# Layer 2's weights loaded and halved one piece a pass, over five passes of layer 1 instead of three

### What does this kernel compute?

```python
e = stack of tbl_f[ids[:, f]]                       # (512, 39, 32)
for i in range(3):                                  # hidden = x at first
    z = einsum('bmd,bnd->bmnd', x, hidden).reshape(B, -1, D)
    cur = relu(einsum('bcd,co->bod', z, Ws[i]) + bs[i][None, :, None])   # 200 outputs
    if i != 2:
        hidden, direct = cur[:, :100, :], cur[:, 100:, :]
    else:
        direct = cur
    finals.append(direct)
z = sum(concatenate(finals, axis=1), axis=-1)
h = concatenate([z, dense_ctx], axis=1)
h = maximum(h @ W_top1 + b_top1, 0.0)
h = maximum(h @ W_top2 + b_top2, 0.0)
y = h @ W_top3
```

### What does the change do?

Layer 2 has five pieces, numbered 0 to 4. Before, pieces 0 and 1 are loaded behind the loads of pass 13 and halved behind its third and fifth unit, pieces 2 and 3 so in pass 14, and piece 4 in pass 15. After, piece n belongs to pass 11 + n: it is loaded behind that pass's loads and halved behind its third unit. So pieces 0 and 1 move two and one passes forward (to 11 and 12), piece 2 from pass 14 to 13, piece 3 stays in pass 14 but goes from the fifth unit to the third, and piece 4 stays where it was.

```diff
-W2_PASSES = [PASS_OF[1, CHUNKS - 3], PASS_OF[1, CHUNKS - 2], PASS_OF[1, CHUNKS - 1]]
-SPLIT_BEHIND |= {FIRST_UNIT[W2_PASSES[n // 2]] + 2 + 2 * (n % 2): FIRST_PIECE[2] + n for n in range(LAYER_PIECES)}
+W2_PASSES = [PASS_OF[1, CHUNKS - LAYER_PIECES + n] for n in range(LAYER_PIECES)]
+SPLIT_BEHIND |= {FIRST_UNIT[p] + 2: FIRST_PIECE[2] + n for n, p in enumerate(W2_PASSES)}
...
-W2_BEHIND = {W2_PASSES[0]: (0, 1), W2_PASSES[1]: (2, 3), W2_PASSES[2]: (4,)}
+W2_BEHIND = {p: (n,) for n, p in enumerate(W2_PASSES)}
```

### What does the profiler show before the change?

The page is one execution under the profiler, slowest core; times in us unless marked ns, Lnnn a source line. Parts: engine busy times, 40 slices in busy tenths (PEclk is TensorE's granted clock), DMA queues, the critical chain, the costliest instruction groups (busy, mean ns, idle before and its releaser), DMA issues.

```text
span 403.4 us, 5888 instructions; the slowest of 8 cores (399.1 to 403.4 us)
## 1 busy us (share of the span) xinstructions
PE 356.5 (88%) x2356; PEld 352.5 (87%) x2356; DVE 343.0 (85%) x234; ACT 218.1 (54%) x510; POOL 25.3 (6%) x29
## 2 busy tenths in 40 slices
PE   0055899689999999999998999999999999999982
PEld 0045899589999999999998999999999999999981
DVE  1233998899999999999999999999999999999720
ACT  1011558283656374738484736676675757566610
POOL 3775000000000000000000000000000000000000
PEclk9996699769999999999999999999999999999995
DMA  4458789987947457888848283989466473910000
GB/s 141 91 137 233 207 249 245 221 216 207 219 117 200 148 133 181 225 207 214 211 122 213 69 208 92 231 211 214 135 143 163 110 190 81 230 42 0 2 0 0
DMA packets 24067, 63.12 MB, mean 156 GB/s; under 512 B 7399, under 2 KB 12939, under 8 KB 23937
## 3 DMA queue, kind: packets, MB, share of 16 engines
q1 hardware_dynamic: 20725, 59.70, 58.5%
q10 hardware_dynamic: 2548, 2.74, 2.4%
q0 software_dynamic: 768, 0.32, 0.9%
HBM read 60.58 MB, written 2.17 MB: 156 GB/s over the span
## 4 chain that ended last, share of the span: by engine, by line
PE 67%; DVE 11%; DMA 10%; SPq 5%; issue 4%; POOL 1%; ACT 0%; DVEq 0%; ACTq 0%
PE mix L662 64%; DVE z L582 5%; DMA x_rows<-gathered 4%; DVE z_lo L596 4%; DMA hidden<-hidden_rows 4%; PE mix L677 2%; SPq L322 2%; DVE w_split L549 1%; SPq L288 1%; SPq L314 1%; DMA all_ids<-ids 1%; PE mix L708 1%; DMA gathered<-table,table_rows 1%; POOL gathered L421 1%; DVE copied L602 0%
## 5 line engine op out<-in xcount | busy, mean ns | idle before, releaser
L662 PE MATMUL mix<-w_split,z_hi 126*128 126x400 f32 (+2 forms) x1104 | 226.0, 355 | 24.7 <-issue 23.3
L662 PEld LDWEIGHTS mix<-w_split,z_hi 126*128 126x128 f32 (+2 forms) x1104 | 201.6, 194 | 25.2 <-issue 23.2
L443 ACT ACTIVATE z_hi<-z 126x1792 fp32r<-126x1792 f32 (+5 forms) x91 | 136.7, 1503 | 108.5 <-DVE z L582 101.1
L596 DVE TENSOR_TENSOR z_lo<-z,z_hi 126x1792 fp32r<-126x1792 f32 (+5 forms) x91 | 161.0, 1770 | 0.2 <-issue 0.2
L582 DVE TENSOR_TENSOR z<-fields,hidden 126x1792 f32<-126x1792 f32 (+3 forms) x81 | 144.6, 1785 | 10.0 <-PE mix L662 7.0
L662 PEld LDWEIGHTS mix<-w_split,z_lo 126*128 126x128 f32 (+2 forms) x1104 | 140.6, 197 | 12.0 <-DVE z_lo L596 8.0
L662 PE MATMUL mix<-w_split,z_lo 126*128 126x200 f32 (+2 forms) x1104 | 141.6, 279 | 9.2 <-DVE z_lo L596 5.6
L488 ACT ACTIVATE mix<-mix,bias 100x32 f32<-100x32 f32 x176 | 44.7, 255 | 0.0
L450 ACT ACTIVATE copied<-mix 128x400 f32<-128x400 f32 x24 | 12.1, 505 | 47.9 <-PE mix L662 32.2
L488 ACT ACTIVATION_READ_ACCUMULATOR mix<-mix,bias 100x1 f32 x176 | 35.9, 204 | 0.0
L582 DVE TENSOR_TENSOR z<-pairs,x_own 117x1792 f32<-117x1792 f32 (+2 forms) x10 | 16.5, 1647 | 14.2 <-DMA pairs<-x_rows 14.2
(11 more groups left out here) (21 smaller groups left out, 16.6 us busy)
## 6 DMA issues: line engine op xcount, KB each, us to landing
fields<-x_rows SPq DMA_DIRECT2D x16, 882.0 KB
fields<-x_rows SPq DMA_DIRECT2D x16, 756.0 KB
fields<-x_rows SPq DMA_DIRECT2D x16, 640.0 KB, 13.2
pairs<-x_rows SPq DMA_DIRECT2D x6, 819.0 KB
hidden<-hidden_rows SPq DMA_DIRECT2D x16, 252.0 KB
w_raw<-w SPq DMA_DIRECT2D x4, 689.1 KB
w_raw<-w SPq DMA_DIRECT2D x4, 590.6 KB
hidden<-hidden_rows SPq DMA_DIRECT2D x16, 128.0 KB, 11.0
```

Source lines behind the costliest of these rows:

```text
L443: act.activation(z_hi[k % Z_SLOTS][area(k)], z[k % Z_SLOTS][area(k)], ACT.Copy).then_inc(hi_made, 1)
L596: dve.tensor_tensor(z_lo[k % Z_SLOTS][area(k)], z[k % Z_SLOTS][area(k)], z_hi[k % Z_SLOTS][area(k)].bitcast(F32), ALU.subtract).then_inc(l ...
L662: mm = pe.matmul(place[:, b, 0:len(halves) * MIX], part[k % Z_SLOTS][rows, i, P * b:P * (b + 1)], w[layer][rows, halves[0]:halves[-1] + 1, ...
```

### What were the times without the change?

| | |
|---|---|
| time, median of 3 executions | 410.01 us (406.7, 410.01, 430.26) |
| profiled execution: time, span of the slowest core | 405.25 us, 403.4 us |
| spans of the 8 cores | 399.1 to 403.4 us |
| PE busy (matmuls) | 356.5 us, 88% |
| DVE busy | 343.0 us, 85% |
| ACT busy | 218.1 us, 54% |
| chain that ended last | PE 67%, DVE 11%, DMA 10% |

### Faster or slower?

Run time went down by 0.5%.

| | before | after |
|---|---|---|
| median of 22 executions each | 406.56 us | 404.74 us |
| ratio after / before | | 0.995, 95% interval 0.9931 to 0.9968 |
| profiled execution: time, span of the slowest core | 405.25, 403.4 us | 404.72, 402.9 us |
| DVE busy | 343.0 us | 342.4 us |
| chain: PE, DVE | 67%, 11% | 72%, 7% |

The change gains 0.5%, about 2.0 us (0.995 of 406.56; 1.3 to 2.8 by the interval). The ratio leaves out the few executions in which one die ran at a lower granted clock. With 22 executions the time before is 406.56 us, not the 410.01 of the first three.

A forecast was written before the change was run, and what follows sets the result against it. TensorE's passes of 18.67 us were taken to pace layer 1's end, with VectorE nearly level. The loss there falls from 2.5 to 1.1 us, a gain of about 1.4; from 410.01 measured it took 407.5 us, range 403.5 to 411.

The forecast's parts named there:

- The loss before: Layer 1's last five passes, kernel before: 95.89 us against 93.35 at TensorE's pace of 18.67 us, so about 2.5 us lost.
- The spare time in a pass: VectorE in layer 1's last passes: busy 19.24 of 20 us, so about 0.71 us to spare in a pass.
- The halvings' time: VectorE's five halvings of layer 2's weights: 5 x 1.349 = 6.75 us.
- The lead: VectorE ahead of TensorE in layer 1's last passes: absorbs some 2.1 us of the halvings left after the spare time.
- the ceiling: Most the change could gain in layer 1's last five passes: 2.5 us, against an expected gain of about 1.4 us.
- The earlier loads: Loads moved to earlier passes, no wait expected; at worst VectorE waits for DMA, about +8 us; slower by over 2%: 0.03.
- The absolute time: Whole kernel after the change: 407.5 us, range 403.5 to 411, taken from the measured 410.01 us.

### Why was the prediction right, and which terms were mis-sized?

**The cause is VectorE's time, and spreading its five subtractions over five passes gains 1.9 us.** The prediction said that TensorE paces layer 1 while VectorE has a little spare time in each pass; that two halvings in a pass use it up and more; and that a piece a pass lets more of the spare time meet them. With VectorE's subtractions for layer 2's weights left out, the loads unchanged and ScalarE's work raised, every pass took 18.65 us on TensorE and the kernel 402.61 us against 405.39. With the loads spread as after and the halvings left where they were, three of the passes together took 58.35 us, as in the kernel before, where the change makes them 56.5, and the ratio was 0.9988 (0.9963 to 1.0013). So the halvings' places made the gain and the loads did not.

**The loss before was right.** The last five passes of layer 1 were said to lose 2.5 us against TensorE's pace. They lose 2.59 (95.89 us, where five undisturbed passes of 18.66 take 93.30), and the loss is gone when the subtractions are.

**The spare time in a pass was taken too small.** The prediction took 0.71 us, from VectorE's 19.24 busy us in a window of 20, scaled to a pass. It is 0.96. The timeline of VectorE in the changed kernel (start us, us, instruction, and in brackets the idle time before it) has a pass with no halving and no wait between two adds for the turn (L602), and a wait for TensorE in the pass behind it:

```profile
105.78 0.57 DVE L602 TENSOR_TENSOR copied<-mix,copied 128x400 f32<-128x400 f32 x1
106.26 2.02 DVE L582 TENSOR_TENSOR z<-fields,hidden 126x1792 f32<-126x1792 f32 x1
108.20 1.75 DVE L596 TENSOR_TENSOR z_lo<-z,z_hi 126x1536 fp32r<-126x1536 f32 x1
109.86 1.75 DVE L582 TENSOR_TENSOR z<-fields,hidden 126x1536 f32<-126x1536 f32 x1
...
123.48 0.57 DVE L602 TENSOR_TENSOR copied<-mix,copied 128x400 f32<-128x400 f32 x1
...
132.58 1.75 DVE L596 TENSOR_TENSOR z_lo<-z,z_hi 126x1536 fp32r<-126x1536 f32 x1
134.62 2.03 DVE L582 TENSOR_TENSOR z<-fields,hidden 126x1792 f32<-126x1792 f32 x1 [0.29 <-PE mix L662]
```

A pass of VectorE takes 123.48 - 105.78 = 17.70 us; TensorE's takes 18.66; the difference is 0.96. Two things hid the rest. The window of 20 us, 130 to 150 us of the kernel before, held the waits of one pass alone (at 134.74 and 138.27 us; the next one is at 153.40), so its 0.76 idle us were those of a pass and were not to be scaled down. And busy time hides some 0.2 us, because listed durations overlap in a filled stretch: the instruction of 2.02 us is followed by the next after 1.94, that of 1.75 us at 108.20 after 1.66. At a wait the same tail has nothing to overlap with and counts as busy: behind the 1.75 us from 132.58 the next could have started near 134.24 and started at 134.62, 0.38 us late, of which the trace shows 0.29 as idle. A pass has two such waits. The Trainium skill, Perfetto Trace Analysis, section Optimizing Scalar/DVE Operations, puts VectorE's access overhead on SBUF at some 60 ns and says that the profiled latency holds about twice that, as the half for the write's acknowledgement overlaps with the next instruction. The trace agrees in kind, with 80 to 90 ns of overlap here.

**The halvings' time was right by luck.** The prediction took five times the mean of all twelve halvings on VectorE, 1.349 us, or 6.75. The five of layer 2 are longer than the mean, 7.21 us as listed, but what they take from VectorE is the time from the start of each to the start of the next instruction: 1.52, 1.32, 1.52, 1.32 and 1.12 us, 6.80 in all. The timeline of the kernel before has them, and the adds for the turn (L602):

```profile
179.19 0.57 DVE L602 TENSOR_TENSOR copied<-mix,copied 128x400 f32<-128x400 f32 x1
...
186.88 1.61 DVE L549 TENSOR_TENSOR w_split<-w_raw,w_split 126x1400 fp32r<-126x1400 f32 x1
188.40 1.48 DVE L582 TENSOR_TENSOR z<-fields,hidden 128x1280 f32<-128x1280 f32 x1
...
194.81 1.40 DVE L549 TENSOR_TENSOR w_split<-w_raw,w_split 126x1200 fp32r<-126x1200 f32 x1
196.13 1.75 DVE L582 TENSOR_TENSOR z<-fields,hidden 126x1536 f32<-126x1536 f32 x1
...
199.74 0.57 DVE L602 TENSOR_TENSOR copied<-mix,copied 128x400 f32<-128x400 f32 x1
...
220.28 0.57 DVE L602 TENSOR_TENSOR copied<-mix,copied 128x400 f32<-128x400 f32 x1
...
239.10 0.57 DVE L602 TENSOR_TENSOR copied<-mix,copied 128x400 f32<-128x400 f32 x1
```

**The lead was too large, because the spare time was too small.** The prediction had VectorE's lead over TensorE absorb 2.1 us once, as the remainder of its sum. Three layouts of the same halvings now give it, as VectorE's excess over TensorE's pace less what TensorE lost. The third is a kernel with the changed kernel's loads and the five halvings pushed into the last two passes; it took 406.54 us, against 405.39 for the kernel before.

| halvings in the passes | VectorE's passes, us | excess over 18.66 each | lost on TensorE | lead |
|---|---|---|---|---|
| before: 2, 2, 1 | 20.55, 20.54, 18.82 | 3.93 | 2.59 | 1.34 |
| after: 1, 1, 1, 1, 1 | 19.23, 19.03, 19.23, 19.02, 18.81 | 2.02 | 0.69 | 1.33 |
| all in two: 3, 2 | 22.08, 20.13 | 4.89 | 3.55 | 1.34 |

VectorE's passes are the spacing of its adds for the turn. The lead is 1.34 us whichever way the halvings lie. With the halvings and the spare time each read by itself, this one lead fits all three sums: after, 6.80 of halvings - 5 x 0.96 - 1.34 = 0.66 us lost, measured 0.69; before, 6.80 - 3 x 0.96 - 1.34 = 2.58, measured 2.59; all in two, 6.80 - 2 x 0.96 - 1.34 = 3.54, measured 3.55. The passes after show that the lead is used up first: VectorE's excess there grows to 0.57, 0.94, 1.51, 1.87 and 2.02 us, and TensorE loses nothing until it passes 1.34, in the third. What sets the lead, and whether more buffers would raise it, was not tried.

**So the gain was under-sized, 1.4 us against 1.9.** In the difference of the two sums the halvings and the lead cancel, and what is left is the spare time of two more passes: 2 x 0.71 in the prediction, 2 x 0.96 in the trace. The 2.5 us named as the ceiling was not reached, since 0.7 us stays.

**The earlier loads did no harm.** The way in which the prediction let the change lose was a wait of VectorE for field rows, some 2 us in each of four passes. The prediction set the DMA share of 0.56 at 130 to 150 us against 0.71 at 190 to 210 us, but in the kernel before that second window is that of the last piece alone: the first four were queued at 155.8 and 174.2 us, and their windows, 150 to 170 and 170 to 190 us, had 0.75 and 0.84. The share at 130 to 150 us did rise, from 0.56 to 0.80, but from 100 to 280 us the trace of the changed kernel has no wait of VectorE for DMA on any core; on the slowest it waits for TensorE alone, 0.29 us at 134 and 0.35 us at 266.

**The absolute time.** 404.74 us lies in the range of 403.5 to 411; the likeliest value, 407.5, was 2.8 us too high, mainly since it leaned on a median of three, 410.01 us, where 22 executions give 406.56. From 406.56 the forecast gain of 1.4 us gives 405.2.

### What carries over to other kernels?

In this kernel, side work on the faster of two nearly level engines was free up to its spare time in a pass (0.96 us) plus a lead that is used up once (1.34 us). Where two engines run nearly level, spread side work so that each pass gets no more than its spare. Take the spare time from the spacing of a repeated instruction in a pass without waits (here 17.70 against 18.66 us), not from the busy share, which showed a quarter less. Take the cost of side work likewise, from its start to the start of the next instruction (6.80 us here, listed as 7.21). A gain of half a per cent is better read from the same stretch on all cores than from the span of the slowest core, which moved by 0.5 us here while the stretch moved by 1.9.

### What did the hardware show beside that?

From the start of the last turn to the end of the head's last activation the cores of one execution took 6.9 to 10.3 us; these 3.4 us are more than the whole gain. Two cores show how the granted clock goes with it. On the slowest core of the changed kernel (core 3) the clock was 1.00, the level of 2.4 GHz, until 388 us, 0.54 in the 2 us from there and 0.50, the level of 1.2 GHz, from 390 to 396 us, and the sixteen matmuls of the head's second layer (L708) took 3.62 us. On core 1 of the same execution it was 1.00 from 378 to 388 us, and they took 1.95 us. Before that, TensorE had gaps on both cores: it was busy for 1.21 and 1.70 of 2 us from 384 and from 386 us on core 3, and for 1.30 and 1.70 from 382 and from 384 us on core 1. What decides on which core the clock falls was not tried.
